# Last biases as rows added by VectorE, a third subtraction in the first layer, and the keys' tail in place of zero products

**Profiler page.** The page is one execution under the profiler, slowest core; times in us unless marked ns, Lnnn a source line. Parts: engine busy times, 40 slices in busy tenths (PEclk is TensorE's granted clock), DMA queues, the critical chain, the costliest instruction groups (busy, mean ns, idle before and its releaser), DMA issues.

```text
span 72.5 us, 1704 instructions; the slowest of 8 cores (71.1 to 72.5 us)
## 1 busy us (share of the span) xinstructions
PE 67.2 (93%) x626; PEld 56.8 (78%) x626; DVE 33.7 (47%) x96; ACT 34.6 (48%) x143; POOL 14.4 (20%) x22
## 2 busy tenths in 40 slices
PE   5999969899999999999999999999999999979960
PEld 5979639778989998768899976997356888958950
DVE  2012499742840339689800084359557030290540
ACT  0700299941330339899755012217999633711800
POOL 7991000000300000577100030000555200030000
DMA  0799999999999999999720000000000000000001
GB/s 0 221 172 259 308 281 291 306 287 300 308 226 330 363 314 274 278 295 273 209 93 9 0 0 0 0 9 0 0 0 0 0 0 0 0 0 9 0 0 45
DMA packets 6713, 9.89 MB, mean 137 GB/s; under 512 B 721, under 2 KB 5041, under 8 KB 6706
## 3 DMA queue, kind: packets, MB, share of 16 engines
q1 hardware_dynamic: 6512, 9.60, 46.0%
q10 hardware_dynamic: 194, 0.20, 1.1%
HBM read 9.71 MB, written 0.08 MB: 135 GB/s over the span
## 4 chain that ended last, share of the span: by engine, by line
PE 77%; ACT 10%; DMA 5%; DVE 3%; issue 2%
PE bank L255 27%; PE bank L388 11%; ACT probs L571 9%; PE bank L302 8%; PE bank L334 7%; PE bank L290 5%; DMA first_k<-in_first_k 5%; PE bank L441 3%; PE bank L265 3%; PE bank L313 3%; PE bank L420 3%; PE bank L400 2%; PE bank L550 2%; DVE nmax L684 2%; PE bank L383 1%
## 5 line engine op out<-in xcount | busy, mean ns | idle before, releaser
L571 ACT ACTIVATE probs<-bank,nmax 128x77 f32<-128x77 f32 (+1 forms) x52 | 17.0, 374 | 4.9 <-DVE nmax L684 4.9
L571 ACT ACTIVATION_READ_ACCUMULATOR probs<-bank,nmax 128x1 f32 x52 | 12.4, 240 | 0.0
L867 POOL TENSOR_TENSOR probs<-probs,recip 128x308 f32<-128x308 f32 (+1 forms) x9 | 7.7, 850 | 21.0 <-DVE recip L703 21.0
L388 PE MATMUL bank<-nT,w 128*128 128x128 f32 x80 | 10.0, 280 | 0.0
L302 PEld LDWEIGHTS bank<-second,probs 128*77 128x77 f32 (+1 forms) x60 | 6.8, 145 | 4.0 <-issue 3.8
L388 PEld LDWEIGHTS bank<-nT,w 128*128 128x128 f32 x80 | 9.2, 192 | 0.5
L302 PE MATMUL bank<-second,probs 128*77 128x128 f32 (+1 forms) x60 | 8.5, 276 | 1.0 <-ACT probs L571 0.9
L684 DVE TENSOR_REDUCE nmax<-bank 128x4 f32<-128x308 f32 (+3 forms) x17 | 7.7, 495 | 2.7 <-PE bank L290 2.5
L871 POOL TENSOR_TENSOR rstd<-mv,half 128x1 f32<-128x1 f32 x3 | 1.7, 551 | 28.0 <-DVE mv L762 28.0
L255 PE MATMUL bank<-wo,oT 128*128 128x160 f32 x40 | 6.2, 307 | 0.0
L255 PEld LDWEIGHTS bank<-wo,oT 128*128 128x128 f32 x40 | 5.5, 190 | 0.5 <-issue 0.5
(11 more groups left out here) (107 smaller groups left out, 101.0 us busy)
## 6 DMA issues: line engine op xcount, KB each, us to landing
w<-in_w SPq DMA_DIRECT2D x5, 640.0 KB, 9.4
wo<-in_wo SPq DMA_DIRECT2D x2, 800.0 KB, 12.3
wk<-in_wk SPq DMA_DIRECT2D x2, 640.0 KB, 8.2
wv<-in_wv SPq DMA_DIRECT2D x1, 1280.0 KB, 17.3
w<-in_w SPq DMA_DIRECT2D x1, 400.0 KB, 7.4
second<-in_second SPq DMA_DIRECT2D x1, 384.0 KB, 6.2
first_k<-in_first_k SPq DMA_DIRECT2D x2, 128.0 KB, 3.6
tails_qk<-in_tails SPq DMA_DIRECT2D x4, 64.0 KB, 7.7
```

Source lines behind the costliest of these rows:

```text
L388: return nc.tensor.matmul(dst[:, n * TOK:n * TOK + TOK], w1[:, w, col:col + 128], nT[:, :], start=False, stop=last)
L571: done = nc.scalar.activation(probs[:, g, c], bank("S", a, tile)[:, j * keys:j * keys + keys], ACT.Exp, bias=nmax[:, a, g, first + j:first ...
L867: nc.gpsimd.tensor_tensor(p, p, recip[:, a, g, :].unsqueeze(2).broadcast_to([128, 4, keys]), ALU.mult).then_inc(norm_done, 1)
```

**Starting point.**

| what | value |
|---|---|
| time, median of 3 | 74.06 us (73.96 to 74.12) |
| profiled execution, its own time | 74.25 us |
| its span on the slowest core | 72.5 us (71.1 to 72.5 over the cores) |
| TensorE products busy | 67.2 us, 93% |
| ScalarE busy | 34.6 us, 48% |
| VectorE busy | 33.7 us, 47% |
| GpSimd busy | 14.4 us, 20% |
| DMA traffic | 9.89 MB; 16 DMA engines near full until about 35 us |
| chain that ended last | PE 77%, ACT 10%, DMA 5%, DVE 3%, issue 2% |

**Task.**

```python
# per batch element: x 128x160, context 77x256
# layer 0: 20 heads of width 8, keys and values from the context, no normalisation before it
x = softmax(q0 @ k0.T / sqrt(8)) @ v0 @ wo0 + bo0 + x
# layer 1: 20 heads of width 64
n = layer_norm(x, ln1_g, ln1_b)
x = x + attention(n, n, wq1, wk1, wv1) @ wo1 + bo1        # self-attention
n = layer_norm(x, ln2_g, ln2_b)
x = x + attention(n, ctx, wq2, wk2, wv2) @ wo2 + bo2      # the context's keys and values
h = layer_norm(x, ln3_g, ln3_b) @ w1 + b1
a, gate = split(h)
x = (a * gelu(gate)) @ w2 + b2 + x
```

**Modification.** The bias of the first layer stays a product of ones. The three later biases are loaded as rows on all 128 partitions (a new transfer of 240 KB) and are added where VectorE copies the residual out of PSUM. Their products are left out, the one that began the last output (F2) too. Group 4 of the first layer joins groups 1 and 3 in SUBTRACTED; the copy of the turned group 3 goes from VectorE to ScalarE. The first half of the product of the keys' tail takes the place of two products of zeros, and the tail of the keys is finished before the tail of the queries. The product of zeros between the first layer's turns is left out, one is added after the last attention, and the heads of groups 3 and 4 come ahead of the turning of the reciprocals.

```diff
--- before.py
+++ after.py
@@ -32,10 +32,10 @@
 SECOND = {"wv0": 2 * DIM, "wo0": DIM, "wo0_tail": DIM, "ident": 128}
 VECTORS = {"g": 6, "b": 6, "b1": 2 * FB}
-WARM_UP, WARM_KEYS, WARM_TURNS, WARM_AFTER_A2 = 7, 2, 1, 6
-SUBTRACTED = ((0, 1), (0, 3))
+WARM_UP, WARM_AFTER_A2 = 7, 7
+SUBTRACTED = ((0, 1), (0, 3), (0, 4))
@@ -125,7 +125,8 @@
         xT_tail, wq0_tail = columns(first_q_tail, FIRST_Q_TAIL)
         wv0, wo0, wo0_tail, ident = columns(second, SECOND)
         wv0 = wv0.rearrange("p (c n) -> p c n", c=2)
-        x_in, bias, vectors = sb("x_in", [128, DIM]), sb("bias", [128, 4 * DIM]), sb("vectors", [128, sum(VECTORS.values())])
+        x_in, bias, vectors = sb("x_in", [128, DIM]), sb("bias", [128, DIM]), sb("vectors", [128, sum(VECTORS.values())])
+        bias_rows = sb("bias_rows", [128, 3 * DIM])
         ln_g, ln_b, b1 = columns(vectors, VECTORS)
         w1 = sb("w1", [128, 5, INNER])
         tails_qk, tails_v, tails_q2, tails_ff = sb("tails_qk", [128, 768]), sb("tails_v", [128, V1N]), sb("tails_q2", [128, 384]), sb("tails_ff", [128, 384])
@@ -162,6 +163,7 @@
         drained = [sem(f"drained{j}") for j in range(8)]
         ld_k0, ld_k1, ld_q, ld_q_tail, ld_second, ld_x, ld_bias, ld_vectors = (sem(f"ld_{n}") for n in ("k0", "k1", "q", "q_tail", "second", "x", "bias", "vectors"))
+        ld_bias_rows = sem("ld_bias_rows")
         ld_wv2, ld_wo1, ld_wo2, ld_w2 = (sem(f"ld_{n}") for n in ("wv2", "wo1", "wo2", "w2"))
         ld_wk2 = [sem(f"ld_wk2_{part}") for part in range(2)]
         ld_w1 = [sem(f"ld_w1_{j}") for j in range(5)]
@@ -226,6 +228,7 @@
             load_keys(1)
             sp.dma_start(x_in[:, :], d["x"]).then_inc(ld_x, 16)
             sp.dma_start(vectors[:, :], d["vectors"]).then_inc(ld_vectors, 16)
+            sp.dma_start(bias_rows[:, :], d["bias"][DIM:4 * DIM].unsqueeze(0).broadcast_to([128, 3 * DIM])).then_inc(ld_bias_rows, 16)
             for j, kind in ((WQ1, "Q"), (WK1, "K")):
                 for _, first, count, r, col in (tile for tile in QK_TILES if tile[0] == kind):
                     load_tail(j, tails_qk, r, col, 128 * first, 128 * count)
@@ -344,7 +347,7 @@
                     pe.wait_ge(ones_ready, 1)
                 else:
                     pe.wait_ge(*is_drained("OUT", k - 1))
-                products(bank("OUT", k)[:, 0:DIM], [(ident, xb[:, k, :] if k else x_in[:, :]), (ones[:, :], bias[:, k * DIM:k * DIM + DIM])], True, False)
+                products(bank("OUT", k)[:, 0:DIM], [(ident, xb[:, k, :])] if k else [(ident, x_in[:, :]), (ones[:, :], bias[:, :])], True, False)
             def output(a, pair):
                 dst, wo = bank("OUT", a)[:, 0:DIM], wo1 if a == 1 else wo2
@@ -444,19 +447,18 @@
             for _ in range(WARM_UP):
                 nc.tensor.matmul(banks[0][:, 0:TOK], constant, constant, start=True, stop=True)
             keys0, queries0 = bank("CK")[:, 0:CTXP], bank("CQ")[:, 0:TOK]
+            keys0_tail, queries0_tail = bank("CKT")[:, 0:CTXP], bank("CQT")[:, 0:TOK]
             pe.wait_ge(ld_k0, 16)
             products(keys0, [(wk0[:, 0, 0:MAIN], ctxT[:, 0, :])], True, False)
             pe.wait_ge(ld_q, 16)
             products(queries0, [(wq0[:, 0:MAIN], xT)], True, False)
-            pe.wait_ge(zeros_ready, 1)
-            warm(WARM_KEYS, 0)
+            products(keys0_tail, [(wk0[:, 0, TAIL:DIM], ctxT[:, 0, :])], True, False)
             pe.wait_ge(ld_k1, 16)
             products(keys0, [(wk0[:, 1, 0:MAIN], ctxT[:, 1, :])], False, True).then_inc(*fills("CK"))
             pe.wait_ge(ld_q_tail, 16)
             products(queries0, [(wq0_tail[:, 0:MAIN], xT_tail)], False, True).then_inc(*fills("CQ"))
-            products(bank("CQT")[:, 0:TOK], [(w[:, TAIL:DIM], t) for w, t in ((wq0, xT), (wq0_tail, xT_tail))]).then_inc(*fills("CQT"))
-            products(bank("CKT")[:, 0:CTXP], [(wk0[:, c, TAIL:DIM], ctxT[:, c, :]) for c in range(2)]).then_inc(*fills("CKT"))
+            products(keys0_tail, [(wk0[:, 1, TAIL:DIM], ctxT[:, 1, :])], False, True).then_inc(*fills("CKT"))
+            products(queries0_tail, [(w[:, TAIL:DIM], t) for w, t in ((wq0, xT), (wq0_tail, xT_tail))]).then_inc(*fills("CQT"))
             pe.wait_ge(*is_drained("CK"))
             pe.wait_ge(*is_drained("CQ"))
             for g in range(GROUPS - 1):
@@ -473,12 +475,11 @@
             turn(0, 2)
             turn(0, 3)
             free("AV", 0, 0)
-            warm(WARM_TURNS, place[("AV", 0, 0)][0])
             turn(0, 4)
             pe.wait_ge(*is_drained("CV"))
             heads0((0, 1, 2))
+            heads0((3, 4)).then_inc(*fills("AV", 0, 0))
             turn_reciprocals()
-            heads0((3, 4)).then_inc(*fills("AV", 0, 0))
             residual(0)
             pe.wait_ge(divided0, 1)
             products(bank("OUT", 0)[:, 0:DIM], [(o0[:, :], wo0)], False, False)
@@ -535,8 +536,6 @@
             output(2, 1)
             output(2, 2)
             pe.wait_ge(*is_drained("AV", 2, 0))
-            free("F2")
-            products(bank("F2")[:, 0:DIM], [(ones[:, :], bias[:, 3 * DIM:4 * DIM])], True, False)
             warm(WARM_AFTER_A2, place[("AV", 2, 0)][0])
             turn_normalised(2)
@@ -545,9 +544,10 @@
             for n in (0, 2, 1, 3):
                 ten_mains(WFF, 2, "F", n, FB)
             pe.wait_ge(ld_w2, 16)
+            free("F2")
             for c in range(FB):
                 pe.wait_ge(gated_done, c + 1)
-                done = nc.tensor.matmul(bank("F2")[:, 0:DIM], gated[:, c, :], w2[:, c, :], start=False, stop=(c == FB - 1))
+                done = nc.tensor.matmul(bank("F2")[:, 0:DIM], gated[:, c, :], w2[:, c, :], start=(c == 0), stop=(c == FB - 1))
             done.then_inc(*fills("F2"))
         @block.scalar
@@ -556,7 +556,7 @@
             act.wait_ge(zeroed_q_tail, 1)
             act.dma_start(first_q_tail[0:TAIL, :], d["first_q_tail"]).then_inc(ld_q_tail, 16)
             act.wait_ge(zeroed_bias, 1)
-            act.dma_start(bias[0:1, :], d["bias"].unsqueeze(0)).then_inc(ld_bias, 16)
+            act.dma_start(bias[0:1, :], d["bias"][0:DIM].unsqueeze(0)).then_inc(ld_bias, 16)
             def exps(a, g):
                 keys = KEYS[a]
@@ -622,6 +622,7 @@
             exps(0, 3)
             exps(0, 4)
             turned(0, 1)
+            turned(0, 3)
             turned(0, 4)
             act.wait_ge(*is_filled("RT"))
             nc.scalar.activation(spread_t[:, :], bank("RT")[:, 0:TOK], ACT.Copy)
@@ -769,7 +770,8 @@
                 nc.vector.tensor_scalar(scaled[:, k, MAIN:], z[:, k, MAIN:], rstd[:, k, :], None, ALU.mult).then_inc(z_done, 1)
                 dve.wait_ge(centred, 2 * k + 2)
                 nc.vector.tensor_scalar(scaled[:, k, 0:MAIN], z[:, k, 0:MAIN], rstd[:, k, :], None, ALU.mult).then_inc(z_done, 1)
-                nc.vector.tensor_copy(xb[:, k + 1, :], x).then_inc(*drains("OUT", k))
+                dve.wait_ge(ld_bias_rows, 16)
+                nc.vector.tensor_tensor(xb[:, k + 1, :], x, bias_rows[:, k * DIM:k * DIM + DIM], ALU.add).then_inc(*drains("OUT", k))
             def normalised_tail(k):
                 dve.wait_ge(*is_filled("LTT", k))
@@ -792,7 +794,7 @@
             turned(0, 0)
             turned(0, 2)
             sums(0, 3)
-            turned(0, 3)
+            sums(0, 4)
             spread_reciprocals()
             divide_heads0()
             normalise(0)
```

**After the run.** Run time went down by 0.85%.

The changed kernel takes 73.45 us (median of 12 runs) against 73.95 us for the kernel before in the same comparison. The ratio is 0.9915 with a 95% interval of 0.9891 to 0.9939: 0.63 us faster, between 0.45 and 0.81 us. Half of the 1.25 us that were forecast came.

A forecast was written before the change was run, and what follows sets the result against it. TensorE's list of products was taken to set the pace, except in the first layer's softmax, where ScalarE and VectorE alternate. Terms 0.65 + 0.25 + 0.45 = 1.35 us, kept as 1.25: 72.8 us, range 72.3 to 73.5.

The forecast's parts named there:

- the first layer's softmax: End of the first layer: one exponential for four, moved copy, heads before reciprocals, residual's products no longer holding the output product; 0.25 us.
- the bias products: Residuals: each product held TensorE about 0.27 us; second comes off nearly in full, first partly; together 0.45 us.
- The bias before the feed-forward: Bias product ahead of the feed-forward: its place is filled by a product of zeros, so nothing gained.
- The first projections: Start of the kernel: zeros held the chain 0.85 us, the bound; fewer tail pieces in the slow time; 0.65 us taken.
- one landing, that of the second halves of the keys: First projections: the second half of the keys must have landed by then; no wait for it seen behind the zeros.
- What was said against it: First layer: without zeros TensorE's clock falls, or VectorE is late; 74.4 us with slower products; chance of slower 0.04.
- The addition of the rows: Residuals: adding a row instead of copying costs VectorE nothing on the path.

**Why the forecast had the sign and half of the size.**

The change made the kernel 0.63 us faster (ratio 0.9915, interval 0.9891 to 0.9939); 1.25 us were forecast. The time of 73.45 us lies just inside the range of 72.3 to 73.5 us, at its slow end, and partly by luck: one term was too small by 0.22 us and two were too large, by 0.35 and 0.45 us.

**The main cause is the first layer's softmax, which was forecast smallest.** With the third subtraction, the moved copy, the new order and the omitted product of zeros between the turns alone, the kernel was 0.47 us faster (0.29 to 0.66); its trace has 0.38 us of it, from the first maximum to the statistics, on seven of eight cores. On most cores the first heads of the first layer now start 5.3 us after VectorE's first maximum of the scores instead of 5.89: 0.58 us. 0.20 us are given back, as the division now waits until the reciprocals are turned (3.96 us from the heads to the statistics, 3.76 before). The forecast had 0.25 us in all. It weighed ScalarE's sum, an exponential in place of four against a new copy of 0.6 us, and found nothing left. But what held TensorE was not that sum: the heads stood in its list behind the turn of group 4, and that turn waited for the last of the four exponentials (on the core that ended last it ran from 13.99 us, 0.28 us of idle ahead of it). Before (core 7), the zeros, the last turn and the heads:

```profile
13.33 0.39 PE L265 MATMUL bank<-zeros 128*128 128x128 f32 x2
...
13.99 0.63 PE L302 MATMUL bank<-second,probs 128*77 128x128 f32 x4 [0.28 <-ACT probs L571]
...
14.58 1.07 PE L313 MATMUL bank<-probs_t_ctx,v 128*32 128x128 f32 x24
```

After (core 3), the last three turns and the heads:

```profile
12.04 1.49 PE L305 MATMUL bank<-second,probs 128*77 128x128 f32 x12
...
13.60 1.91 PE L316 MATMUL bank<-probs_t_ctx,v 128*32 128x128 f32 x40
```

With the one exponential the last three turns run together, from 12.04 to 13.53 us on the slowest core after, and the heads follow at 13.60; the new copy comes behind all that, in time for the later heads. The omitted product of zeros has a part in this. Before, its two pieces ran from 13.33 to 13.72 and filled a pause that the exponentials made; left in place, they would now stand between the joined turns and cost about 0.2 us of the 0.58 us (an estimate, two pieces at the pitch of 0.11 us). No run separates the omitted zeros from the single exponential. The reorder is right for this kernel: with it alone undone, TensorE stood 0.37 us before VectorE's reciprocals and the stretch from the heads took 4.18 us.

**The step that failed outright is the bias products (0.45 us forecast, none measured).** Each held TensorE for 0.27 us between its neighbours, and that was taken as nearly what it costs, on the premise that outside the first layer's softmax whatever leaves TensorE's list counts nearly in full. With the biases as rows alone the ratio was 1.0007 (0.9989 to 1.0025), and the loading of the rows by itself gave 1.0007 too. What stood behind each product was waiting for something else. In the self-attention the last turn follows VectorE's division: that ended at 35.73, the turn's weights loaded at 35.85; in the changed kernel, without the product, it ended at 34.92, the weights loaded at 35.04, again 0.12 us later. Only the turn's first product came closer to the division's end, 0.15 us behind it instead of 0.25 us. In the attention to the context the heads stand behind ScalarE's copy of the turned group: they start 0.26 us behind its end instead of 0.29 us, and TensorE idles 0.17 us once the product is gone. The Trainium skill says in "Perfetto Trace Analysis", under "Per-engine timelines", that the reported start of a TensorE instruction is the moment when it begins to fetch its data, which comes behind its wait for semaphores; the same 0.12 us in both kernels agree with a start that follows the division. The forecast saw the division and called the gain partial; the ends of the division and of the copy stood in the timeline of the kernel before, and the room between them and what starts next is some 0.1 us in all.

That 0.1 us is there inside the cores' spans: with the biases as rows alone the mean over all cores fell from 71.54 to 71.47 us and the longest span from 72.08 to 72.05 us (means of 28 and 11 executions). What cancels it lies outside the spans: the measured time exceeds the longest span by 1.89 us, against 1.77 us before. With the transfer of the rows alone added it is 1.79 us, as in the 17 executions of the kernel before beside it, so the transfer does not make it; what does stays open.

The bias before the feed-forward was worth nothing, as forecast: the way from the statistics to the next turn is 1.67 us in both traces.

**The first projections were right in kind and too large (0.65 us forecast, 0.30 us measured with them alone, 0.10 to 0.49).** Two things take the rest. First, TensorE's early pieces of 128 columns come at a pitch of 0.21 us and later at 0.11 us, and the moment at which the pitch changes differs from core to core, from about 4 to 7 us into the span, with the zeros or without them. The forecast read 0.13 us as the pitch behind the zeros, but that is a mean of pieces at both. On the core that ended last in the changed kernel, two products of the same form, of two pieces each, show the pitch before and after its change:

```profile
6.00 0.69 PE L258 MATMUL bank<-first_q_tail 128*128 128x128 f32 x2
...
7.16 0.39 PE L258 MATMUL bank<-first_q_tail 128*128 128x128 f32 x2
```

On that core 16 pieces took 3.28 us to the scores, the longest way of its eight cores; the longest way before was 3.74 us, for 20 pieces. Four pieces less are thus 0.46 us there, not 0.85. The forecast expected fewer pieces in the slow time, and that is what failed in this term: on the cores that ended last, 11 pieces came at the slow pitch before and 12 after, so what left were pieces at the fast pitch. The other traces say the same: the longest way to the scores is 3.43 to 3.79 us in the four kernels with 20 pieces and 3.28 to 3.54 us in the four with 16, 0.30 us less in the mean. The time is set by the slowest of eight cores, and in each of these eight traces at least one core changes late. The profile shows the granted clock as 1.00 over the whole of these stretches, so which level the pieces ran at is not told by it. The Trainium skill, "TensorE: Matmul & The Clock Gate", "What's actually happening", gives this engine two levels, 1.2 and 2.4 GHz; a pitch that nearly halves would suit them, but no row here names the level.

Second, a core that comes out early runs into a load. With the projections alone changed, the core that ended last was one that had waited 0.82 us for the context keys' weights between its first turns. With those weights made to land earlier in the changed kernel, that wait was gone on all cores, the ratio stayed (0.9911), and the last core, by 0.1 us, was one that waited 1.1 us for the tails of the next weights. The forecast looked at one landing, that of the second halves of the keys, and took the rest to be there microseconds early.

**What was said against it did not happen.** The granted clock is 0.999 or 1.000 on every core of the changed kernel's profile, and behind the first maximum no stretch of the first layer became slower for want of the products of zeros: the 0.20 us given back belong to the new order. The addition of the rows costs VectorE 0.32 us, the same as the copy that it replaces.

The three parts alone add up to 0.47 + 0.30 - 0.05 = 0.72 us, against 0.63 us together; the intervals leave no need of an interaction.

What stays open is how the gain of a middle core becomes that of the time. Stage by stage a middle core gains 0.49 + 0.58 - 0.20 + 0.11 = 0.98 us in the two profiled executions, and their longest spans differ by 1.0 us. Over many executions the mean over all cores is 71.54 us before and 70.93 us after (the kernel before read 71.60 us in another comparison), so the two profiled executions lie further apart than is usual. By the same mean the softmax part alone gives 0.40 us, the projections alone 0.31 us and the biases alone 0.07 us. Of the gain within the spans, some 0.05 us is lost outside them (1.83 us between the longest span and the time, against 1.77 and 1.79 us in the two sets of the kernel before).

**What to carry to other kernels.**

A product taken off the busiest engine is worth only the time by which it makes the next product start later than what else that product waits for; read the other releaser's end, and the usual distance from it to the start (0.15 us behind a VectorE instruction here), before counting the duration. If the time is that of the slowest of several cores, price a gain at the start on the core that is slowest there, and look up the landing of every load between the gain and the end, as the early cores run into them. When work moves from a chain onto its neighbour, order the consumer again: here the same rebalancing is worth 0.22 us less with the old order of the products.

**What the runs showed of the hardware.**

The pitch of TensorE's first pieces halves (0.21 to 0.11 us) at a moment between about 4 and 7 us that differs among the cores of one execution, with products issued back to back on most of them and the granted clock shown as 1.00 throughout. The spread that it makes, 2.40 to 3.74 us for the same 20 pieces, is twice the gain of the whole change. Adding a row of 128x160 from SBUF to one in PSUM took VectorE 0.32 us, the same as the copy from PSUM alone.
